# Router product, store order and shared-expert weight loads moved in a one-core language-model tower

### What does this kernel compute?

```python
h = onehot(x) @ embeddings                      # 8 x 512 x 256
n = layernorm(h)
k, q, v = (short_conv(n @ W.T + b, conv) for ...)
k, q = k / norm(k), q / norm(q);  b = sigmoid(...) * k;  v = sigmoid(...) * silu(v)
# per chunk of a sequence, in order:
inv = inverse(eye + tril(Bi @ Ki.T, -1))
Ui = inv @ (Vi - Bi @ W_t)
W_new = W_t + Ki.T @ Ui
W_avg = coef1 * W_avg + coef2 * W_t + Ki.T @ (Ui * w_i)
O_i = Qi @ W_avg * a + Qi @ W_t * c + T_mat * (Qi @ Ki.T) @ Ui
h = h + rmsnorm(O) @ Wout.T + bout
xn = layernorm(h);  scores = xn @ router        # top 2 of 8, gate = sigmoid
h = h + shared(xn) + sum_over_experts(w_out(silu(w_in(g * xn)) * w_swiglu(g * xn)))
```

### Which lines change?

Five moves. (1) The router product of a step with an item stands behind the item's first product and the state product; VectorE takes the score after the state update in such steps. (2) An item's store of z and inner sums (`store_zo`) is issued before the next item's load, and apart from the store of its queries (`store_sums`). (3) In the first stage the 16 query stores of a batch are issued in two halves, each ahead of one half of the Gram stores, and behind the item moves that they preceded. (4) In the last batch the loads that open the second stage (`start_next`) are issued before all of these. (5) The two Gram buffers `nx` become views of one tile `keep` that lives to the end; in step 18 of the second stage the shared expert's three weights and the first input of the expert block are loaded into it, where the expert block loaded them at its own start.

```diff
+        keep = sb(top, "gram_then_shared_expert", [P, 4, KH * F])
...
-        nx = [sb(tail, f"nx{i}", [P, C, 2, C]) for i in range(2)]
+        nx = [keep[:, 2 * i:2 * i + 2]... for i in range(2)]
+        shared_wi, shared_ws = (keep[:, i].rearrange("p (k f) -> p k f", k=KH) for i in range(2))
+        shared_wo = keep[:, 2].rearrange("p (f d) -> p f d", f=FK)
+        first_xnT = keep[:, 3].rearrange("p (k l) -> p k l", k=KH)
...
-        def store_rest(sp, r):
+        def store_zo(sp, r):
             b, t, i = r // TILES, r % TILES, r % 2
             sp.wait_ge(T["z_ready"], r + 1)
             sp.wait_ge(T["inner_ready"], r + 1)
             sp.dma_start(zo_dram[t * CH:(t + 1) * CH, b], zo_out[i][:].rearrange("p w h d -> p (w h d)")).then_inc(s_zo_st[i], 16)
+
+        def store_sums(sp, r):
+            b, t, i = r // TILES, r % TILES, r % 2
             sp.wait_ge(T["q_ready"], r + 1)
             sp.dma_start(qy_dram[b // GROUP, t * CH:(t + 1) * CH, :, b % GROUP].rearrange("c p x -> p c x"),
...
         def move_item(sp, r, more=True):
+            if r:
+                store_zo(sp, r - 1)
             if more:
                 load_x(sp, r + 1)
             store_y(sp, r)
             if r:
-                store_rest(sp, r - 1)
+                store_sums(sp, r - 1)
             if more:
                 load_scores(sp, r + 1)
...
+            def store_queries(sp, b, m):
+                for f in range(4):
+                    for w in range(2):
+                        sp.dma_start(qT_dram[b, :, ...], qT[m * 4 * DH + f * DH:...]).then_inc(s_st, 16)
...
                     sp.wait_ge(s_nrm, b * 4 + 4)
-                    for f in range(4):
-                        for m in range(2):
-                            for w in range(2):
-                                sp.dma_start(qT_dram[b, :, ...], qT[m * 4 * DH + f * DH:...]).then_inc(s_st, 16)
+                    if b == B - 1:
+                        start_next(sp)
                     if b == AHEAD - 1:
                         load_x(sp, 0)
                         load_scores(sp, 0)
                     if b >= AHEAD:
+                        store_zo(sp, r + 2)
                         load_x(sp, r + 4)
                         store_y(sp, r + 3)
-                        store_rest(sp, r + 2)
+                        store_sums(sp, r + 2)
                     for half in range(2):
+                        store_queries(sp, b, half)
                         sp.wait_ge(s_ng, b * TILES + 2 * half + 2)
                         for t in range(2 * half, 2 * half + 2):
                             sp.dma_start(n_dram[b, :, t * P:(t + 1) * P, :].rearrange("g p x -> p g x"),
                                          ng[:, t]).then_inc(s_ngst, 16)
-                        if half == 0 and b == B - 1:
-                            start_next(sp)
...
+                    if s == step_of[ITEMS - 1] + 3:
+                        sp.wait_ge(s_inv, B)
+                        for i in range(2):
+                            sp.wait_ge(s_xnT_out[i], 16 * TILES // 2)
+                        sp.dma_start(first_xnT, xnT_dram[0]).then_inc(s_xnT[0], 16)
+                        for dst, src in ((shared_wi, w_in), (shared_ws, w_sw), (shared_wo, w_out)):
+                            sp.dma_start(dst, src[E]).then_inc(s_shared, 16)
...
-                    if s >= 4:
+                    if s >= 4 and r is None:
                         route(s - 4)
                     if r is not None:
                         apply_inverse(pe, r, p_i, True)
                     if s < NT:
                         grow(s)
+                    if s >= 4 and r is not None:
+                        route(s - 4)
+                    if s < NT:
                         take_o(s)
                         read_q(s)
...
-                    if s >= 4:
+                    if s >= 4 and s not in item_in:
                         take_score(s - 4)
                     if s < NT:
                         state_out(s)
+                    if s >= 4 and s in item_in:
+                        take_score(s - 4)
...
-                    load_xnT(0)
-                    for dst, src in ((wi, w_in), (ws, w_sw), (wo, w_out)):
-                        sp.dma_start(dst[:, SHARED], src[SHARED]).then_inc(s_shared, 16)
                     for j in range(3):
                         load_rows(j)
```

More of the change, by code:

```diff
@@ L146, in build @@
         tail = ExitStack()
-        nx = [sb(tail, f"nx{i}", [P, C, 2, C]) for i in range(2)]
+        nx = [keep[:, 2 * i:2 * i + 2].rearrange("p a x -> p (a x)").rearrange("p (k e j) -> p k e j", e=2, j=C) for i in range(2)]
+        shared_wi, shared_ws = (keep[:, i].rearrange("p (k f) -> p k f", k=KH) for i in range(2))
+        shared_wo = keep[:, 2].rearrange("p (f d) -> p f d", f=FK)
+        first_xnT = keep[:, 3].rearrange("p (k l) -> p k l", k=KH)
+        s_shared = top.enter_context(nc.semaphore("c_weights_shared"))
+        s_xnT = [top.enter_context(nc.semaphore(f"c_xnT_loaded{i}")) for i in range(2)]
         xt = [sb(tail, f"xt{i}", [P, C, 2, C]) for i in range(2)]
@@ L442, in first_stage @@
             s_blank = sem(top, "unit_blanked")
+            def store_queries(sp, b, m):
+                for f in range(4):
+                    for w in range(2):
+                        sp.dma_start(qT_dram[b, :, f * C + w * DH:f * C + (w + 1) * DH, m::2].rearrange("t d n l -> d n t l"),
+                                     qT[m * 4 * DH + f * DH:m * 4 * DH + (f + 1) * DH].rearrange("d n (t l) -> d n t l", t=TILES)
+                                     ).then_inc(s_st, 16)
             def sync(sp, start_next):
@@ L467, in sync @@
                     sp.wait_ge(s_nrm, b * 4 + 4)
-                    for f in range(4):
-                        for m in range(2):
-                            for w in range(2):
-                                sp.dma_start(qT_dram[b, :, f * C + w * DH:f * C + (w + 1) * DH, m::2].rearrange("t d n l -> d n t l"),
-                                             qT[m * 4 * DH + f * DH:m * 4 * DH + (f + 1) * DH].rearrange("d n (t l) -> d n t l", t=TILES)
-                                             ).then_inc(s_st, 16)
+                    if b == B - 1:
+                        start_next(sp)
                     if b == AHEAD - 1:
@@ L493, in sync @@
                     sp.wait_ge(s_ngst, 64 * (b + 1))
-                    sp.dma_start(nx[b % 2][:].rearrange("p i g j -> p (i g j)"),
+                    sp.dma_start(nx[b % 2].rearrange("p i g j -> p (i g j)"),
                                  n_dram[b].rearrange("g (c i) x -> (g c) (i x)", i=C)).then_inc(s_nx, 16)
@@ L1026, in sync @@
                         load_scores(sp, BREAK + 1)
+                    if s == step_of[ITEMS - 1] + 3:
[5 more added lines that the diff above has]
+                            sp.dma_start(dst, src[E]).then_inc(s_shared, 16)
                     if s == step_of[ITEMS - 1] + 2:
-                        store_rest(sp, ITEMS - 1)
+                        store_zo(sp, ITEMS - 1)
+                        store_sums(sp, ITEMS - 1)
             def gpsimd(pool):
@@ L1398, in build @@
         with ExitStack() as ctx:
-            SHARED = E
             UNITS = B * FK
             X_IN, ROWS = 5, 4
[L1402 to L1405, removed]
+            wi = sb(ctx, "wi", [P, E, KH, F])
+            ws = sb(ctx, "ws", [P, E, KH, F])
+            wo = sb(ctx, "wo", [P, E, FK, D])
+            xnT = [first_xnT, sb(ctx, "xnT_c1", [P, KH, L])[:]]
             x_rows = [sb(ctx, f"x_rows{i}", [P, 2, D]) for i in range(3)]
@@ L1435, in build @@
             p_x = ps(ctx, "p_x", [P, KH, P])
-            s_shared = sem(ctx, "c_weights_shared")
             s_w = sem(ctx, "c_weights")
-            s_xnT = [sem(ctx, f"c_xnT_loaded{i}") for i in range(2)]
             s_rows_in = [sem(ctx, f"c_rows_loaded{i}") for i in range(3)]
@@ L1464, in load_xnT @@
                             sp.wait_ge(S["sw_summed"], FK * (b - 1))
-                        sp.dma_start(xnT[b % 2][:], xnT_dram[b]).then_inc(s_xnT[b % 2], 16)
+                        sp.dma_start(xnT[b % 2], xnT_dram[b]).then_inc(s_xnT[b % 2], 16)
                     def load_expert(e):
@@ L1510, in shared_up @@
                         for k in range(KH):
-                            ins = pe.matmul(p_m[n % 2][:], wi[:, SHARED, k, cols], xnT[b % 2][:, k, :],
+                            ins = pe.matmul(p_m[n % 2][:], shared_wi[:, k, cols], xnT[b % 2][:, k, :],
                                             start=(k == 0), stop=(k == KH - 1))
@@ L1516, in shared_up @@
                         for k in range(KH):
-                            ins = pe.matmul(p_s[n % 2][:], ws[:, SHARED, k, cols], xnT[b % 2][:, k, :],
+                            ins = pe.matmul(p_s[n % 2][:], shared_ws[:, k, cols], xnT[b % 2][:, k, :],
                                             start=(k == 0), stop=(k == KH - 1))
@@ L1527, in shared_down @@
```

(2 more changed lines are left out.)

### What does the profiler show before the change?

One profiled execution on the slowest core, in us unless ns is written; L12 is line 12 of the kernel. 1 busy time (PEld: TensorE's weight loads), 2 busy tenths in 40 slices (PEclk: granted clock), 3 DMA queues, 4 the chain that ended last, 5 costly groups with the idle time before them and its releaser, 6 DMA issues. The chain is left out here.

```text
span 1483.3 us, 28728 instructions
## 1 busy us (share of the span) xinstructions
PE 1182.9 (80%) x10846; PEld 795.2 (54%) x10846; DVE 767.8 (52%) x1707; ACT 516.2 (35%) x1049; POOL 391.3 (26%) x366
## 2 busy tenths in 40 slices
PE   4755686666666745678679969999999999999997
PEld 2643454444444434556557745666566666666664
DVE  4699989696959793587347872111211111112111
ACT  3454363545444532333242323331122222222221
POOL 6100223131111115323153005660022222222222
PEclk9888788888888876777798989999999999999999
DMA  6744677686777778866696748852123223222232
GB/s 261 220 114 120 162 195 209 172 206 194 182 201 182 216 191 261 237 206 197 191 272 199 218 159 319 322 157 75 35 44 47 47 44 47 47 45 47 45 47 30
DMA packets 235446, 228.67 MB, mean 154 GB/s; under 512 B 87060, under 2 KB 176052, under 8 KB 234160
## 3 DMA queue, kind: packets, MB, share of 16 engines
q1 hardware_dynamic: 187968, 169.10, 40.6%
q10 hardware_dynamic: 30976, 37.76, 8.0%
q0 software_dynamic: 16368, 19.96, 7.7%
HBM read 117.39 MB, written 115.62 MB: 157 GB/s over the span
## 5 line engine op out<-in xcount | busy, mean ns | idle before, releaser
L1702 DVE TENSOR_TENSOR hid_all<-p_s,silu 128x512 f32<-128x512 f32 x103 | 71.3, 692 | 379.4 <-PE p_s L1553 249.7
L1752 POOL DMA_INDIRECT out_h<-y_sb,x_in x71 | 110.6, 1558 | 360.9 <-DVE y_sb L1714 338.4
L1610 ACT ACTIVATE silu<-p_m 128x512 f32<-128x512 f32 x103 | 61.5, 597 | 328.0 <-PE p_m L1546 223.4
L175 DVE TENSOR_TENSOR xt<-xt,prod 128x62 f32<-128x62 f32 (+15 forms) x248 | 146.5, 591 | 4.3
L172 DVE TENSOR_TENSOR prod<-nx,xt 128x62 f32<-128x62 f32 (+15 forms) x248 | 142.5, 574 | 2.5
L820 DVE SCALAR_TENSOR_TENSOR cv<-raw,conv_sb,cv 128x512 f32<-128x512 f32 x144 | 109.4, 764 | 54.1 <-ACT raw L710 53.1
L1568 PE MATMUL p_y<-wo,hid_all 128*128 x568 | 134.4, 379 | 0.8 <-ACT hid_all L1627 0.8
L1546 PE MATMUL p_m<-wi,xT_c 128*128 x284 | 133.6, 592 | 0.5 <-ACT xT_c L1623 0.5
L1553 PE MATMUL p_s<-ws,xT_c 128*128 x284 | 133.6, 593 | 0.0
L569 PE MATMUL p_p<-xT,wqkv_sb 128*128 128x512 f32 x192 | 114.2, 737 | 0.7 <-ACT xT L700 0.7
L1568 PEld LDWEIGHTS p_y<-wo,hid_all 128*128 128x128 f32 x568 | 102.5, 190 | 12.4 <-issue 1.4
(11 more groups left out here) (155 smaller groups left out, 2120.6 us busy)
## 6 DMA issues: line engine op xcount, KB each, us to landing
slots_in_dram<-xt SPq DMA_DIRECT2D x18, 520.0 KB, 5.4
x_in<-slots_in_dram SPq DMA_DIRECT2D x71, 130.0 KB, 2.1
q_channels_dram<-qT SPq DMA_DIRECT2D x128, 64.0 KB
k_tokens_dram<-h ACTq DMA_DIRECT2D x32, 256.0 KB, 4.9
beta_kv_dram<-h ACTq DMA_DIRECT2D x8, 1024.0 KB
scores_dram<-h ACTq DMA_DIRECT2D x8, 1024.0 KB
chunk_gram_dram<-h SPq DMA_DIRECT2D x32, 256.0 KB, 4.8
nx<-chunk_gram_dram SPq DMA_DIRECT2D x8, 1024.0 KB, 8.5
```

What stands on the lines that cost most here:

```text
L175: ins = dve.tensor_tensor(kept, kept, pr, ALU.add)
L1610: act.activation(silu[n % 2][:], p_m[n % 2][:], ACT.Silu).then_inc(S["silu_ready"], 1)
L1702: dve.tensor_tensor(dst, p_s[n % 2][:], silu[n % 2][:], ALU.mult).then_inc(S["hid_ready"], 1)
L1752: pool.indirect_dma_start(token_rows, bass.IndirectOffsetOnAxis(x_in[s % X_IN][:, D:D + 1].bitcast(U32), 0), y_sb[s % 2][:], None, compute ...
```

### How long did it take before?

| | before |
|---|---|
| median of 3 runs | 1483.38 us (1474.13 to 1487.17) |
| profiled execution, its time | 1485.05 us |
| profiled execution, span | 1483.3 us |
| granted TensorE clock, mean of the span | 0.887 |
| TensorE products (PE) busy | 1182.9 us (80%) |
| VectorE (DVE) busy | 767.8 us (52%) |
| ScalarE (ACT) busy | 516.2 us (35%) |
| GpSimd (POOL) busy | 391.3 us (26%) |
| bytes moved by DMA | 228.67 MB, mean 154 GB/s |

### What did the forecast say?

The prediction took TensorE's nearly unbroken chain of waits as the bound: whatever starts it earlier ends the kernel earlier. It summed 8.5 + 6 + 3 + 5.5 - 2 = 21 us off 1483.4 us, predicting 1463 us, range 1449 to 1477.

### Did it help?

The kernel needs nearly the same time, 0.46% less.

The changed kernel takes 1477.43 us (median of 20 runs, 1469.11 to 1486.03) against 1483.22 us for the kernel before (median of 20 runs, 1474.13 to 1493.51): a ratio of 0.9954, 95% interval 0.9935 to 0.9973. That is faster by half a per cent, where 1463 us, with a range of 1449 to 1477 us, was forecast. The profiled execution took 1477.68 us and spans 1475.9 us, 7.4 us less than before.

What follows compares the result with a forecast made beforehand.

Steps and rivals of the forecast that it cites:

- Earlier z stores win 3 us: Second stage: earlier z stores may take 3 us off the waits for z loads that remain outside the handover.
- The way to a slower kernel: First stage: split query stores delay each Gram reload, 3 us for each of 8 batches; 1500 us; slower by over 1% 0.04.
- The handover wins 8.5 us: Between first and second stage: earlier opening loads remove VectorE's idle gap of 8.48 us, counted as 8.5 us.
- The router product wins 6 us: Second stage: half of TensorE's 15.0 us wait before the router product goes, 6 us; six of nine waits in item steps.
- The shared weights win 5.5 us: Start of expert stage: TensorE's 5.5 us wait for the last shared weight goes, as weights and first input are already there.
- 2 MB in step 18 cost 2 us: Second stage, step 18: moving 2 MB ahead of the next steps' loads is charged 2 us.

### Why was the prediction wrong?

The forecast was 21 us off 1483.4 us; 5.8 us came (medians of 20 runs). The main cause of the shortfall is one store of the program, in the first stage. The changed order puts an item's store of z and inner sums ahead of the next item's load on SyncE's queue, and takes away the 16 query stores that stood before both. SyncE then stood for 14.1 us, in four batches, until ScalarE had copied the inner sums, and the next item's load stood behind. The first stage ended at 567.8 us in place of 554.1 us. With that store alone put back behind the load it ended at 558.6 us, 9.2 us sooner, and the kernel took 1470.2 us (0.9881 of the kernel before, where the change has 0.9954); with every early z store put back 555.1 us and 1462.3 us (0.9853). With the one store back the queue still waited 8.2 us in its place, for y, but the load was out before. So its waits there fell by 5.9 us only, and the stage by 9.2 us, which fits a loss by the load that stands behind the wait; the two were not tried apart. In the two kernels with this wait ahead of the load the first stage ended at 567.8 and 571.7 us, in the six others between 554.1 and 560.2 us.

The steps of the prediction, one by one:

- **Earlier z stores win 3 us.** This is the step that failed. The store was looked at as a thing that would land sooner, not as a wait that would hold a queue. It cost about 9 us of the first stage. No gain of its own is shown either: the wait for z before step 12, which it should shorten, was 10.2 us before, 7.5 us after, and 8.1 us with all z stores back. The loss is there only with both parts of the new order. With the early z stores kept and all 16 query stores put back ahead of them, the first stage ended at 554.7 us and the kernel took 1466.2 us, since the queue had work until the inner sums were there. With the query stores split in the kernel before, and z stores late, it took 1478.3 us, no loss.
- **The way to a slower kernel.** The prediction blamed the split of the query stores, with an estimated 3 us for each of 8 batches. The split alone cost nothing (ratio to before 0.9967). A loss in the right stage was seen as possible, but put down to the wrong part and left out of the sum.
- **The handover wins 8.5 us.** The prediction took the whole of VectorE's gap, the idle time before the second stage's weight scaling, as won. The gap did go, but no gain is seen from it. TensorE reached the second item's product at 580.6 us with the gap, in the kernel before, and at 580.5 and 580.4 us in two kernels without it, whose first stages ended within 1 us of that one's; step 4 was reached at 624.3 us with the gap, and at 621.8, 624.1 and 625.8 us in three kernels without it. The next item's load stands behind the last Gram stores and the Gram reload in the same queue. Nor did the early opening loads pay by themselves: put back in their old place, in a kernel that had no gap either way, the kernel took 1467.3 us, and 1470.2 us with them early. The mistake was to price a gap by its own length, and not to ask what the next wait after it is tied to.
- **The router product wins 6 us.** The sign was right, the mechanism was not: the forecast was half of a wait, and hardly any waiting was saved. (Nor do six of the waits lie in steps with an item, as the prediction counted: four do, with 8.8 us.) With the router product and the score copy back in their old place the changed kernel lost all that it had won (1485.9 us, ratio to before 1.0002), and steps 4 to 16 took 141.7 us in place of 131.1 us. TensorE's waits before the router product fell there from 12.9 to 6.6 us, but those for the score copy rose from 0.7 to 6.3 us. 8.2 of the 10.6 us are TensorE's busy time for the same 1860 products, 110.6 against 102.4 us, at a granted clock of 0.81 against 0.87. So that a gain of the forecast's size came is in part luck; why the clock is higher with the new order is not shown.
- **The shared weights win 5.5 us.** Right in kind, and 2 us too small: the expert block became 7.5 us shorter, and it took 592.6 to 594.0 us in the six kernels with this part of the change, 600.4 and 600.9 us in the two without. The wait of 5.5 us went. And before, TensorE came out of that wait at a granted clock of 0.50, as the view of windows of the kernel before shows (clock in the third column from the right):

```profile
882.00:890.00 8.00, 2.09 (x5) 1.19 (x5) 5.49 (x21) 1.44 (x2) 0.00 (x0) 0.50 0.90 327
890.00:894.00 4.00, 4.00 (x5) 1.83 (x6) 1.99 (x5) 0.15 (x1) 0.64 (x1) 0.50 1.06 399
```

  and after the change it had the full clock from the second product group on:

```profile
884.50:888.00 3.50, 3.50 (x7) 1.47 (x6) 3.11 (x16) 0.27 (x1) 0.00 (x0) 0.62 0.97 294
888.00:894.00 6.00, 6.00 (x16) 2.66 (x15) 5.30 (x12) 4.59 (x9) 2.85 (x4) 1.00 0.75 272
```

  The first unit of the block, from its first product to the first down product, took 17.0 us before (889.98 to 906.99 us) and 15.1 us after (884.61 to 899.66 us). 0.50 is the lower of TensorE's two levels, 1.2 GHz. The Trainium skill says on its page "TensorE: Matmul & The Clock Gate", in "Part 1: The HAM clock gate", that an idle array is run at the lower clock; the trace agrees, with 0.50 in the 8 us in which TensorE was busy for 2.09 us.
- **2 MB in step 18 cost 2 us.** No cost is seen: from step 16 to the slot count it took 110.1 to 113.6 us in the six kernels that move them there, 111.5 and 112.2 us in the two that do not.

How the late load becomes 9.2 us of the stage is followed only in part. In the changed kernel VectorE waited 46.4 us for projections from 150 us on, and 40.4 us with the one store back; the rest is VectorE's busy time, 447.8 against 444.2 us for the same 836 instructions. The 144 convolution instructions make that up, with 822 against 794 ns each; what made them longer is not shown. The other 4.5 us of the 13.7 us are not explained: they are within the spread of the kernels without the wait. Nor is it shown whether the other early z stores, those in the item moves of both stages, cost anything: 1470.2 us with them and 1462.3 us without, but the ranges of the two kernels' runs overlap.

On the queue the Trainium skill bears as well. Its page "DMA: Bandwidth & Descriptors", section "Anatomy of one DMA — SWDGE (gpsimd) path", says that DMA engines do not wait on semaphores, and that any such wait is made by the issuing sequencer before it dispatches. The changed kernel's trace agrees, for SyncE's queue: it stood from 464.06 to 467.25 us before the z store, and the next item's load went out behind it, at 467.93 us.

### What carries over to other kernels?

On a queue that issues in program order, the price of moving a store forward is the wait for its source, paid by all that stands behind it: look up when the source is written, and what filled that time until now. When two moves act on the same queue, price them together, since one can take away the work that covered the wait of the other (here neither cost anything without the other). An idle gap is worth its length only if the next wait moves with it; follow the chain one item further before adding it to a sum.

### What did the runs show of the hardware?

- Issuing is not free on SyncE: 16 query stores of 64 KB held its queue for 14.97 us in the kernel before (456.71 to 471.68 us), 0.94 us each, where a single load such as that of `q_i` held it for 0.42 us. With them in front, the waits at the early z stores were 2.1 us in all, and 17.8 us without.
- The same program varies by more than a change like this is worth: 20 runs of the kernel before span 1474.13 to 1493.51 us, 1.3%, and steps 4 to 16 took 145.9 and 139.9 us in the profiles of two kernels that have the same code there. One profile on each side can't carry a difference of 5 us; the end of the first stage could be used, since the two kernels in which the z store waits ahead of the load ended it at 567.8 and 571.7 us and the six others at 554.1 to 560.2 us.
- Steps 4 to 16 hold the same 1860 products in all eight kernels, and TensorE was busy with them for 101.1 to 112.3 us, at a mean granted clock of 0.87 to 0.80. A change of order that saves hardly any waiting can still change the time by the clock.
